# Fourth K group ahead of the third O tile, and the split of the next x spread over slots 5 and 6

### What is the reference?

```python
q, k, v = split_heads(x @ Wq.T), split_heads(x @ Wk.T), split_heads(x @ Wv.T)
a = einsum('bhnd,bhmd->bhnm', q, k) * scale + (adj + adj)[:, None]
p = softmax(a)                                   # rows with no entry give 0
o = merge_heads(einsum('bhnm,bhmd->bhnd', p, v))
x1 = layernorm(x + o @ Wo.T)
W = expert_w[argmax(x1.mean(axis=1) @ router_w + router_b)]
out = adj @ (x1 @ W)
y = relu(batchnorm_of_the_expert(out))
result = layernorm(x1 + y)
```

### Which lines change?

The last K group of a graph is made ahead of the third O tile. HALF_SLOTS gives slot 6 four and two chunks for its two pairs of steps (it was four and none) and slot 7 two and two (it was three and three). The four quarters of the next x are split in steps 2 and 3 of slot 5 and steps 0 and 1 of slot 6, where they were split in the four steps of slot 6, and on VectorE the low part comes behind the step's row maximum and not ahead of it.

```diff
@@ -31,6 +31,7 @@
 ACT_ROOT = (6, 2)
 DVE_ROOT = (6, 3)
 EXP_LEAD = 10
+XT_AT = {(5, 2): 0, (5, 3): 1, (6, 0): 2, (6, 1): 3}
 
 TOTAL_UNITS = 2
 DVE_COPIES = [4 * u + 3 for u in range(16) if u not in (5, 6, 7, 8)]
@@ -39,7 +40,7 @@
 
 TASKS = [
     ("V", 0), ("V", 1), ("V", 2), ("V", 3),
-    ("K", 2), ("O-", 0), ("O-", 1), ("Q", 3), ("O-", 2), ("K", 3),
+    ("K", 2), ("O-", 0), ("O-", 1), ("Q", 3), ("K", 3), ("O-", 2),
     ("O-", 3),
     ("Q+", 0), ("K+", 0), ("sum-", 0), ("S-", 0), ("route-", 0), ("S-", 1),
     ("Q+", 1), ("S-", 2), ("K+", 1), ("S-", 3),
@@ -47,7 +48,7 @@
 ]
 
 COST = {"sum-": 0.7, "route-": 0.1}
-HALF_SLOTS = [4, 4] * 2 + [3, 3] * 4 + [4, 0] + [3, 3] + [2, 1.5] + [3.3, 3.3] * 7
+HALF_SLOTS = [4, 4] * 2 + [3, 3] * 4 + [4, 2] + [2, 2] + [2, 1.5] + [3.3, 3.3] * 7
 
 AHEAD = [("Q+", 0), ("K+", 0), ("Q+", 1), ("K+", 1), ("Q+", 2)]
 
@@ -532,12 +533,13 @@
                         wait(eng, pe["K"], b, GROUPS, GROUPS)
                         wait(eng, ld_at, b, 16, 16)
                     eng.activation(xt[:, 0, j, :], stage[:, j, :], ACT.Copy).then_inc(act_at, 1)
-                if u == 6 and has_next:
-                    if j == 0:
+                if (u, j) in XT_AT and has_next:
+                    t = XT_AT[u, j]
+                    if t == 0:
                         wait(eng, pe["K"], b, GROUPS, GROUPS)
                         wait(eng, pe["Q"], b, GROUPS, GROUPS)
                         wait(eng, ld_xt, b, 16, 32)
-                    eng.activation(xt[:, 0, j, :], stage[:, j, :], ACT.Copy).then_inc(act_xt, 1)
+                    eng.activation(xt[:, 0, t, :], stage[:, t, :], ACT.Copy).then_inc(act_xt, 1)
                 r = HG * u + j
                 e = r + EXP_LEAD
                 exps = e >= 0 and ((attends and e < STEPS) or (has_next and e >= STEPS))
@@ -718,15 +720,16 @@
             has_prev, has_next, attends = kind
             work = plan(u, kind) if u >= 0 else [[]] * HG
             for j in range(HG):
-                if u == 6 and has_next:
-                    wait(eng, act_xt, b, DT, DT + j + 1)
-                    dve_low(eng, xt[:, 1, j, :], stage[:, j, :], xt[:, 0, j, :]).then_inc(dve_xt, 1)
                 r = HG * u + j
                 ahead = u + TOTAL_UNITS
                 if (attends and r + LEAD < STEPS) or (has_next and r + LEAD >= STEPS):
                     dve_logits(eng, b, r + LEAD)
                 if attends and r >= 0 and r in DVE_COPIES:
                     dve_turned(eng, b, r)
+                if (u, j) in XT_AT and has_next:
+                    t = XT_AT[u, j]
+                    wait(eng, act_xt, b, DT, DT + t + 1)
+                    dve_low(eng, xt[:, 1, t, :], stage[:, t, :], xt[:, 0, t, :]).then_inc(dve_xt, 1)
                 if j == 1 and ahead >= 0 and (attends if ahead < UNITS else has_next):
                     dve_total(eng, b, ahead)
                 if j == 3 and u >= 0 and u % 2 == 0 and attends:
```

### What did one profiled run look like?

The page is one execution under the profiler, slowest core; times in us unless marked ns, Lnnn a source line. Parts: engine busy times, 40 slices in busy tenths (PEclk is TensorE's granted clock), DMA queues, the critical chain, the costliest instruction groups (busy, mean ns, idle before and its releaser), DMA issues.

```text
span 2373.7 us, 48551 instructions
## 1 busy us (share of the span) xinstructions
PE 2191.6 (92%) x14496; PEld 1704.6 (72%) x14496; DVE 1677.4 (71%) x4296; ACT 1638.1 (69%) x3876; POOL 1747.5 (74%) x3196
## 2 busy tenths in 40 slices
PE   5789999999999999999999999999999999998864
PEld 3557677777777777777777777777777777776653
DVE  4676868677676867767685867767686776867568
ACT  3676777676676767677676767767676766767357
POOL 3778878787777878777787878777787877777224
PEclk8889999999999999999999999999999999999987
DMA  5897574756657484665657475665747566564877
GB/s 178 270 289 222 156 228 135 252 150 185 192 159 222 140 259 133 201 189 178 194 151 244 139 234 157 193 195 154 227 141 254 140 186 197 175 198 143 319 279 288
DMA packets 212900, 471.60 MB, mean 199 GB/s; under 512 B 40800, under 2 KB 48992, under 8 KB 205856
## 3 DMA queue, kind: packets, MB, share of 16 engines
q1 hardware_dynamic: 211872, 467.45, 63.9%
q10 hardware_dynamic: 768, 1.05, 0.2%
HBM read 269.11 MB, written 65.01 MB: 141 GB/s over the span
## 4 chain that ended last, share of the span: by engine, by line
PE 69%; POOL 10%; DVE 9%; issue 4%; SPq 3%; DMA 2%; ACT 2%; ACTq 0%; POOLq 0%; DVEq 0%
PE t_bank L392 14%; PE p_bank L292 12%; PE p_bank L293 12%; PE p_bank L294 12%; PE o_bank L411 9%; PE s_bank L370 7%; POOL fold L785 5%; POOL fold L787 3%; POOL fold L792 2%; SPq L816 2%; DVE xt L645 1%; DMA qk_w<-qk_split 1%; DVE att L591 1%; PE o_bank L402 1%; DVE sup L645 0%
## 5 line engine op out<-in xcount | busy, mean ns | idle before, releaser
L785 POOL TENSOR_TENSOR fold<-att 128x256 f32<-128x256 f32 x1024 | 766.2, 748 | 348.0 <-DVE nmax L591 248.8
L591 DVE CUSTOM_DVE_ANT_0 att<-s_bank,adj_t 128x512 f32<-128x512 f32 x1024 | 693.7, 683 | 362.2 <-PE s_bank L370 361.6
L485 ACT ACTIVATE att<-att,nmax 128x512 f32<-128x512 f32 x1024 | 738.5, 722 | 165.3 <-POOL fold L785 158.8
L551 ACT ACTIVATE pt<-t_bank 128x512 f32<-128x512 f32 x832 | 490.6, 596 | 367.6 <-PE o_bank L411 252.5
L392 PEld LDWEIGHTS t_bank<-ident,att 128*128 128x128 f32 x4096 | 503.4, 142 | 192.4 <-issue 66.7
L392 PE MATMUL t_bank<-ident,att 128*128 128x128 f32 x4096 | 630.4, 277 | 11.7 <-ACT pt L551 7.0
L787 POOL TENSOR_TENSOR fold<-fold 128x128 f32<-128x128 f32 x1024 | 501.3, 490 | 80.3
L370 PE MATMUL s_bank<-k_stack,q_stack 128*128 128x512 f32 x1024 | 498.0, 487 | 62.7 <-DVE nmax L591 51.5
L792 POOL TENSOR_TENSOR fold<-fold 128x64 f32<-128x64 f32 x1024 | 356.5, 348 | 80.2
L370 PEld LDWEIGHTS s_bank<-k_stack,q_stack 128*128 128x128 f32 x1024 | 197.9, 193 | 82.0 <-DVE nmax L591 57.5
L411 PE MATMUL o_bank<-pt,v 128*32 128x256 f32 x4096 | 248.0, 383 | 3.6 <-issue 2.7
(11 more groups left out here) (371 smaller groups left out, 3689.8 us busy)
## 6 DMA issues: line engine op xcount, KB each, us to landing
q_stack<-qk_t SPq DMA_DIRECT2D x1024, 64.0 KB, 3.5
k_stack<-qk_t SPq DMA_DIRECT2D x1008, 64.0 KB, 2.0
qk_w<-qk_split SPq DMA_DIRECT2D x121, 512.0 KB, 5.3
slot_a<-expert_split SPq DMA_DIRECT2D x16, 2048.0 KB, 8.0
slot_b<-vo_split SPq DMA_DIRECT2D x15, 2048.0 KB, 7.8
slot_a<-vo_split SPq DMA_DIRECT2D x15, 2048.0 KB, 9.5
stage<-in_xT SPq DMA_DIRECT2D x16, 1024.0 KB, 5.7
adj_t<-in_adj SPq DMA_DIRECT2D x64, 256.0 KB, 7.9
```

The costliest lines, as they stand in the source:

```text
L485: eng.activation(att[:, u % 4, j, :], att[:, u % 4, j, :], ACT.Exp, bias=nmax[:, u % 4, j:j + 1], scale=-1.0, accum_out=rsum[:, u % 4, j:j ...
L551: eng.activation(pt[:, j, :, (u % 2) * P:(u % 2 + 1) * P], t_bank[r % 2][:, :].rearrange("p (m n) -> p m n", m=NT), ACT.Copy).then_inc(act ...
L591: eng.tensor_tensor_reduce(out=att[:, u % 4, j, :], in0=s_bank[r % 2][:, :], in1=adj_t[:, t, :], scale=-2.0, scalar=3.0e38, op0=ALU.add, o ...
L785: eng.tensor_tensor(fold1[:, :], a[:, 0:256], a[:, 256:512], ALU.add).then_inc(pool_fold1, 1)
```

### How fast was the old version?

| what | before |
|---|---|
| median of 3 runs | 2375.71 us |
| span of the profiled execution (its time is the span) | 2373.7 us |
| TensorE matmul busy | 2191.6 us (92%) |
| VectorE busy | 1677.4 us (71%) |
| ScalarE busy | 1638.1 us (69%) |
| GpSimd busy | 1747.5 us (74%) |
| mean granted clock of TensorE | 0.969 |
| chain that ended last | PE 69%, POOL 10%, DVE 9% |
| idle of TensorE before the scores (L370), all graphs | 62.7 us, 51.5 of it behind VectorE's nmax (L591) |
| load of the next x (stage<-in_xT), issue to landing | 5.7 us |

### What was predicted before the run?

TensorE was taken to set the pace mid-kernel, except for its slot 6 wait and the clock loss behind it. Of 1.7 to 4.5 us a graph, 2.3 times 15 graphs gives 34 us: 2342 us, range 2322 to 2364 us.

### Faster or slower?

New time over old: 0.9957, so close to no change.

The kernel takes 2365.25 us (median of 5 runs, 2364.37 to 2366.31) where it took 2375.71 us; the ratio is 0.9957 (95% interval 0.9945 to 0.9969). That is 10.5 us less: faster as forecast, but less than a third of the 34 us forecast, and just outside the range of 2322 to 2364 us.

What follows compares the result with a forecast made beforehand.

Steps and rivals of the forecast that it cites:

- the 34 us forecast: Whole kernel: 2.3 us a graph comes back, times 15 graphs with a successor; faster by over 0.2%: chance 0.86.
- TensorE waits for row maxima at the end of slot 6: End of slot 6: no projection chunk for two steps, so TensorE waits for VectorE's row maximum, 24.4 us over ten graphs.
- The row maximum ahead of slot 7's third step (row maximum 40) comes 2 us sooner: VectorE, row maximum at 1207.61: some 2 us sooner, as splits of 0.90 and 0.72 us leave its road.
- an idle 1.51 us: VectorE ahead of its row maximum: 1.51 us stood waiting for ScalarE, claimed no longer to delay that row maximum.
- The wait becomes about 1 us instead of 2.2: TensorE at the row maximum: with one chunk a step where it had none, it waits about 1 us instead of 2.2.
- The clock's loss, 1.7 us in most graphs, comes back: TensorE right behind that wait: clock 0.83 granted over 10 us loses about 1.7 us; after shorter waits it should hold.
- 2.3 us a graph, times 15: Gain taken from the 1.7 to 4.5 us a graph that can come back, over 15 graphs with a successor: 34 us.
- The danger named, that the next x lands too late for the earlier split: Next x, loaded late in slot 4, lands little over 1 us early; 1 us waits each graph would give near 2390 us.

### Why was the prediction right in its direction and wrong in its size?

**The main cause.** TensorE meets two gates in a graph, one behind the other, and the forecast reckoned with the first alone. Row maxima and scores are numbered by their step in the graph, 0 to 63; the scores of a step need the row maximum two steps before them. The first gate lies in slot 7: row maximum 38 before the change, 40 to 42 after it, which VectorE makes beside the layer norm of x1. The second is row maximum 46, at the end of slot 8. VectorE makes it behind the low part of x1, which is written over x1 and so waits until the store of x1 has landed. The scores of slot 9 step 0 need it; they began 0.83 us after its start both before and after (means over graphs 1 to 13), and TensorE waited there in each of these graphs. So a graph could gain only what this row maximum gained, 0.40 us; with what slot 9 added, a graph went from 136.06 to 135.47 us. Both gates stand in the trace of the kernel before, TensorE's waits first, then VectorE in slot 8:

```profile
1203.36 0.49 PE L370 MATMUL s_bank<-k_stack,q_stack 128*128 128x512 f32 x1 [1.84 <-DVE nmax L591]
1204.21 0.47 PE L292 MATMUL p_bank<-xt,qk_w 128*128 128x512 f32 x1 [0.35 <-DVE xt L645]
...
1220.59 0.47 PE L370 MATMUL s_bank<-k_stack,q_stack 128*128 128x512 f32 x1 [0.25 <-DVE nmax L591]
```

```profile
1214.62 1.73 DVE L645 TENSOR_TENSOR x<-x,x1t 128x512 fp32r<-128x512 f32 x2 [0.67 <-DMA x_kept<-x]
...
1219.76 0.67 DVE L591 CUSTOM_DVE_ANT_0 att<-s_bank,adj_t 128x512 f32<-128x512 f32 x1
```

Shown by runs: with the normalisation of x1 cut to one column, TensorE's wait for row maxima in slot 7 fell to 0.7 us a graph and it reached slot 8 step 0 2.2 us sooner, and the kernel took 2364.64 us for 2365.25, a difference within the spread of the runs. With the low part of x1 cut to one column, which opens the second gate, it took 2348.5 us, and with both cut 2330.49 us.

Step by step (times of a graph are us after TensorE's scores of slot 6 step 0):

- *TensorE waits for row maxima at the end of slot 6, 24.4 us over ten graphs, because it has no chunks there.* The wait was there, in the first step of slot 7 behind the two steps without chunks, but it was 18.4 of the 24.4 us; 4.6 us stood at slot 9 step 0, the second gate, and 1.5 us in slot 7 step 2. As a remedy spreading the chunks failed: with the old layout of chunks put back into the changed kernel it took 2364.91 us.
- *The row maximum ahead of slot 7's third step (row maximum 40) comes 2 us sooner, for two splits and an idle 1.51 us leave VectorE's road.* It came 0.72 us sooner (14.25 to 13.53). The idle time could hardly come back: TensorE finished the last O tile at 6.16 us before and 6.14 after, and VectorE, now busy with the splits' new place, ended its addition of that tile no earlier (7.46 and 7.56). Behind it two splits were gone, but there VectorE's making of the weights took 0.99 us for 0.57 and each of the first two operations that normalise x1 0.89 for 0.65 (means over 13 graphs). This term of the sum was too large by a factor of about three.
- *The wait becomes about 1 us instead of 2.2.* It did not: it moved to slot 7 steps 2 and 3 and slot 8 step 0 and is 22.2 us over ten graphs, where the waits in slot 7, with the split x, had been 23.4.
- *The clock's loss, 1.7 us in most graphs, comes back, for after a shorter wait the clock holds.* The clock was at 1.2 GHz in fewer graphs (six for ten), but in the kernel before there was nothing to come back: among graphs 1 to 14 the four in which it held (1, 2, 9, 10) took 135.9 to 136.0 us, the ten others 135.9 to 136.6 us. The stretch at 1.2 GHz was made good by a shorter wait at row maximum 46 (0.20 to 0.64 us for 0.86). In the kernel after it is not free: the eight graphs in which the clock held took 135.2 to 135.4 us, the six others 135.6 to 136.1 us, with row maximum 46 later too. With the old chunk layout the clock held in all of these graphs of the trace, and the kernel was no faster.
- *2.3 us a graph, times 15.* This is the step that failed: waits and clock losses of one stage were added up as if they reached the end of the graph; 0.59 us a graph did. Nothing in the forecast asked what TensorE would meet next, though part of the wait that it counted stood at the second gate already.
- *The danger named, that the next x lands too late for the earlier split,* did not come about: the load landed 0.8 to 1.6 us ahead of ScalarE's split in every graph from 1 to 14, and VectorE waited for that split 0.2 us, once in the run.

The gain that is there is put down to the earlier K group and splits by elimination: with VectorE's split put ahead of the row maximum again the kernel took 2362.73 us, with the old chunk layout 2364.91, both as fast as the whole change; the two were not put back together. Open: why the store of x1 let past half of the copies that fill the K stack, with nothing else changed, cost 6.5 us (2371.75 us), of which the trace shows only a part, in a longer wait for the split of S (the expert layer's) in slot 9; and what sets that wait, which is the longest left when both x1 operations are cut to one column (8.7 us over ten graphs).

The profile of the kernel after has the second gate in two views: SyncE's queue, and VectorE in slot 8.

```profile
1182.03 11.19 SPq L819 DMA_DIRECT2D q_stack<-qk_t  x16
1193.26 0.58 SPq L831 DMA_DIRECT2D qk_w<-qk_split  x1
1194.29 10.02 SPq L819 DMA_DIRECT2D k_stack<-qk_t  x16
1204.35 0.58 SPq L880 DMA_DIRECT2D x_kept<-x  x1
```

```profile
1209.49 1.56 DVE L647 TENSOR_TENSOR x<-x,x1t 128x512 fp32r<-128x512 f32 x2 [1.06 <-DMA x_kept<-x]
...
1212.24 1.69 DVE L647 TENSOR_TENSOR x<-x,x1t 128x512 fp32r<-128x512 f32 x2
...
1214.45 0.68 DVE L593 CUSTOM_DVE_ANT_0 att<-s_bank,adj_t 128x512 f32<-128x512 f32 x1
```

The store (x_kept) is issued at 1204.35 us, when both the layer norm (1204.0) and the 32 copies ahead of it in the queue (1204.3) are through: two roads to the gate of the same length. Shortening either alone brought nothing: the store went out 15.45 us after the scores of slot 6 step 0 with the normalisation cut to one column, and 15.64 us with half of the K copies put behind it, for 15.67 (means over 13 graphs). It lands some 5 us later, and four low parts stand between it and row maximum 46 at 1214.45 us.

### What carries over to other kernels?

Before a wait is counted as gain, look for the next wait downstream of it within the period, and ask by how much what ends that wait comes sooner; the gain is at most the smaller of the two. A cheap sign is in the trace already: if iterations with and without a disturbance (here a stretch at 1.2 GHz, in the kernel before) take the same time, a later wait absorbs it. Where each of two cuts brings little, cut both at once before giving up either.

### What did the runs show of the hardware that was not expected?

Where VectorE's operations on two operands in SBUF overlapped GpSimd's folds, one or the other took longer. The split that took 1.18 us (started at 1192.74) overlaps these lines of GpSimd in the kernel after; the last line is a fold with no such neighbour:

```profile
1192.64 0.73 POOL L788 TENSOR_TENSOR fold<-att 128x256 f32<-128x256 f32 x1
1193.46 0.79 POOL L790 TENSOR_TENSOR fold<-fold 128x128 f32<-128x128 f32 x1
...
1197.68 0.45 POOL L790 TENSOR_TENSOR fold<-fold 128x128 f32<-128x128 f32 x1
```

Between 200 and 2060 us of the kernel after, the 628 folds of L790 that overlap no split, low part, weights or normalisation of VectorE took 0.45 to 0.53 us, the others up to 1.01. The row maximum, which reads PSUM and SBUF, took 0.68 us at 1214.45 beside a fold that took its 0.45. The four splits of the next x took 0.75 us each on average before and 0.88 after, with the same operands: moved work has another price in another place. The Trainium skill's page "SBUF — State Buffer", section "Who interferes with whom", says that a VectorE instruction with two SBUF inputs contends with a GpSimd instruction that reads SBUF; the trace agrees, with 1.18 us for 0.69.

The other surprise was SyncE's queue: 16 copies of 64 KB take 10 to 11 us to issue, and a store of 1 MB that is ready waits behind them (2.1 us with the normalisation of x1 cut to one column, from 13.37 to 15.45 us after the scores of slot 6 step 0). The Trainium skill's page "Perfetto Trace Analysis", section "DMA Optimizations", says that balancing the DMAs over several engines may help where generating their descriptors is the bottleneck; no run here issued these copies from another engine.
